# Loads spread over the attention, one bank of scores copied to SBUF for its maxima, and a new split of the quantization

## The diff under test

- The loads of x move one chunk's 512 tokens so that each partition reads one row of 2 KB (its four tokens lie side by side in memory; the stores likewise). Only chunks 0 to 3 of x and 0 to 2 of the context are loaded ahead of the halves; of the rest one load goes out in each half, after that half's placing copies, and the late weights in half 9.
- ScalarE copies the fourth bank of the scores to SBUF. VectorE takes the maxima of banks 0 and 1, of bank 2, and of the copy; TensorE's turned scores wait for the first two and the copy.
- Of x, VectorE scales and rounds chunk 0, ScalarE scales chunk 1 (VectorE rounds it), and GpSimd scales and rounds the other six.
- Of the hidden values, VectorE scales the first two units, ScalarE seven, and GpSimd scales and rounds unit 4; VectorE's order of rounding and finishing is written out.

```diff
@@ -51,8 +51,7 @@
     NH = 2 * NCH
     UP = [(0, 1, 0), (1, 1, 0)] + [(0, 2, m) for m in range(1, MC)] + [(f, 2, m) for f in (2, 4, 6) for m in range(MC)]
-    BY_DVE = 2
-    H_SCALER = ("dve",) + 3 * ("act",) + ("pool",) + 5 * ("act",)
+    H_SCALER = ("dve", "dve", "act", "act", "pool") + 5 * ("act",)
     UP_BANK = [0, 1] + [2 * (k % 4) for k in range(1, len(UP) - 1)]
...
+        s_copy = sb("s_copy", [P, CH])
...
-        x_tiles = x.rearrange("(t p) d -> p t d", p=P)
-        out_tiles = out.rearrange("(t p) d -> p t d", p=P)
+        x_tiles = x.rearrange("(c p t) d -> p c t d", p=P, t=TPC)
+        out_tiles = out.rearrange("(c p t) d -> p c t d", p=P, t=TPC)
...
@@ -234,7 +240,7 @@
         @block.sync
         def _(sp):
             def load_x(c):
-                sp.dma_start(tiles_of(res, c), tiles_of(x_tiles, c)).then_inc(x_loaded[c], 16)
+                sp.dma_start(tiles_of(res, c), x_tiles[:, c, :, :]).then_inc(x_loaded[c], 16)
             def load_c(c):
                 sp.dma_start(cT[c], ctxT[:, c * CH:(c + 1) * CH]).then_inc(c_loaded[c], 16)
@@ -245,9 +251,7 @@
             load_x(1)
             load_c(1)
             sp.dma_start(mid_sb[:, :], mid).then_inc(mid_loaded, 16)
-            for c in range(2, 4):
-                load_x(c)
-                load_c(c)
+            load_x(2)
             def place(n, c, lanes_placed=range(LANES)):
                 u = c % 2
@@ -257,18 +261,25 @@
             sp.wait_ge(masks_zeroed, 3)
             place(Q, 0, (2, 3))
-            for c in range(4, NCH):
-                load_x(c)
-                load_c(c)
-            sp.dma_start(late_sb[:, :], late).then_inc(late_loaded, 16)
+            load_c(2)
+            load_x(3)
             for i in range(NH):
                 n, c = roped_in(i)
                 if c < NCH:
                     place(n, c)
+                later = (i + 7) // 2 if i % 2 else (i + 6) // 2
+                if later < NCH:
+                    if i % 2:
+                        load_x(later)
+                    else:
+                        load_c(later)
+                elif i == 9:
+                    sp.dma_start(late_sb[:, :], late).then_inc(late_loaded, 16)
             for u in range(len(UNITS)):
                 sp.wait_ge(y_ready, u + 1)
-                sp.dma_start(unit_tiles(out_tiles, u), unit_tiles(res, u)).then_inc(y_stored, 16)
+                c, first, count = UNITS[u]
+                sp.dma_start(out_tiles[:, c, first:first + count, :], unit_tiles(res, u)).then_inc(y_stored, 16)
             sp.wait_ge(y_stored, 16 * len(UNITS))
@@ -334,6 +345,7 @@
                 c, u = i // 2, i // 2 % 2
                 pe.wait_ge(mask_placed[Q][u], 16 * LANES * (c // 2 + 1))
                 pe.wait_ge(max_done, 2 * i + 2)
+                pe.wait_ge(s_copied, i + 1)
                 for t, e, b in batches(i)[2 * part:2 * part + 2]:
                     for h in range(2):
                         for g in range(GROUPS):
@@ -516,7 +528,8 @@
                 first, count, m = UP[k]
                 if UP_BANK[k] == 4:
                     pe.wait_ge(xnT_copied, NCH)
-                pe.wait_ge(q_dve, first + count)
+                pe.wait_ge(q_dve, min(first + count, 2))
+                wait(pe, q_pool, first + count - 2)
                 wait(pe, h_ready, UP_FREE[k])
                 for x in range(count):
                     mm = nc.tensor.matmul(bank[UP_BANK[k] + x], w1q[:, m * P:(m + 1) * P], xqT[:, first + x, :], start=True,
...
@@ -609,10 +625,17 @@
             mask(K, 3)
             mask(Q, 0)
             mask(Q, 1)
+            act.wait_ge(s_done, 1)
+            nc.scalar.activation(s_copy[:, :], bank[3], ACT.Copy).then_inc(s_copied, 1)
             normalise(1, range(TPC))
             place_v(0, 6)
             bias_turned(K, 1)
             take_x(1, 4)
+
+            def copy_scores(i):
+                act.wait_ge(s_done, i + 1)
+                wait(act, last_max, i)
+                nc.scalar.activation(s_copy[:, :], bank[3], ACT.Copy).then_inc(s_copied, 1)
             def copy_xnT(c):
                 act.wait_ge(xnT_psum, c + 1)
@@ -634,6 +657,8 @@
                                          scale=SCALE).then_inc(exp_done, 1)
                 if i + 1 < NH and roped_in(i + 1)[1] < NCH:
                     bias_turned(*roped_in(i + 1))
+                if i + 1 < NH:
+                    copy_scores(i + 1)
                 c = ahead(i)
                 if c >= NCH:
                     copy_xnT(turned_early(i) + 1)
@@ -669,6 +694,8 @@
             copy_xnT(NCH - 1)
             act.wait_ge(scale_step, NH + 1)
             nc.scalar.activation(s1[:, :], sx[:, :], ACT.Copy, scale=wscale[:, 0:1]).then_inc(x_scaled, 1)
+            act.wait_ge(scale_step, NH + 2)
+            nc.scalar.activation(x_int[:, 1, :], flat_tiles(xn2, 1), ACT.Copy, scale=inv_x[:, 0:1]).then_inc(z_act, 1)
             act.wait_ge(x_scaled, 1)
             nc.scalar.activation(b1s[:, :], b1_sb, ACT.Copy, scale=s1[:, 0:1]).then_inc(x_scaled, 1)
             act.wait_ge(x_scaled, 2)
...
@@ -766,26 +794,32 @@
             moments2_of(NH - 2)
             rstd2_of(NH - 1)
-            def scale_x(c):
+            def quantize_x(c):
                 pool.wait_ge(xnT_copied, c + 1)
                 nc.gpsimd.tensor_scalar(x_int[:, c, :], flat_tiles(xn2, c), inv_x[:, 0:1], 0.0, ALU.mult,
                                         ALU.add).then_inc(z_pool, 1)
+                pool.wait_ge(z_pool, c - 1)
+                nc.gpsimd.tensor_scalar(xqT[:, c, :], x_int[:, c, :], 1.0, 0.0, ALU.mult, ALU.add).then_inc(q_pool, 1)
             pool.wait_ge(scale_step, NH + 2)
-            for c in range(BY_DVE, NCH):
-                scale_x(c)
-
-            def scale_h(u):
+            pool.wait_ge(q_dve, 1)
+            for c in range(2, NCH):
+                quantize_x(c)
+
+            def quantize_h(u):
                 c = UNITS[u][0]
-                pool.wait_ge(hq_ready, u - 3)
                 for m in range(MC):
-                    nc.gpsimd.tensor_scalar(h_int[:, u % 4, m, unit_tokens(u)], hidden[:, m, c, unit_tokens(u)], inv_h[:, 0:1],
-                                            0.0, ALU.mult, ALU.add).then_inc(zh_pool, 1)
+                    nc.gpsimd.tensor_scalar(x_int[:, m, :], hidden[:, m, c, :], inv_h[:, 0:1], 0.0, ALU.mult,
+                                            ALU.add).then_inc(zh_pool, 1)
+                pool.wait_ge(o_psum, u - 3)
+                for m in range(MC):
+                    pool.wait_ge(zh_pool, m + 1)
+                    nc.gpsimd.tensor_scalar(hq[u % 4][:, m, :], x_int[:, m, :], 1.0, 0.0, ALU.mult, ALU.add).then_inc(hq_pool, 1)
             pool.wait_ge(h_scaled, 1)
             for u in range(len(UNITS)):
                 if H_SCALER[u] == "pool":
-                    scale_h(u)
+                    quantize_h(u)
         @block.vector
@@ -835,11 +869,15 @@
             def row_max(i):
                 dve.wait_ge(s_done, i + 1)
                 wait(dve, split_done, i - 1)
-                for g in range(0, GROUPS, 2):
-                    nc.vector.tensor_reduce(nmx[i % 2][:, g:g + 2, :].rearrange("p g x -> p (g x)"),
-                                            scores[:, g:g + 2, :].rearrange("p g (x k) -> p (g x) k", k=SEQ),
+                for first, end in ((0, 2), (2, 3)):
+                    nc.vector.tensor_reduce(nmx[i % 2][:, first:end, :].rearrange("p g x -> p (g x)"),
+                                            scores[:, first:end, :].rearrange("p g (x k) -> p (g x) k", k=SEQ),
                                             X, ALU.max, negate=True).then_inc(max_done, 1)
+                dve.wait_ge(s_copied, i + 1)
+                nc.vector.tensor_reduce(nmx[i % 2][:, 3, :], s_copy[:, :].rearrange("p (x k) -> p x k", k=SEQ),
+                                        X, ALU.max, negate=True).then_inc(last_max, 1)
                 dve.wait_ge(max_done, 2 * i + 2)
+                dve.wait_ge(last_max, i + 1)
                 wait(dve, mT_psum, i - 1)
                 nc.vector.tensor_reduce(nmx_parts[i % 2][:, :, 0:8], nmx[i % 2][:, :, :].unsqueeze(3), X, ALU.max).then_inc(hi_done, 1)
                 dve.wait_ge(hi_done, i + 1)
@@ -1042,14 +1080,12 @@
             nc.vector.reciprocal(inv_x[:, :], sx[:, :]).then_inc(scale_step, 1)
             dve.wait_ge(scale_step, NH + 2)
-            def round_x(c):
-                if c < BY_DVE:
-                    dve.wait_ge(xnT_copied, c + 1)
-                    nc.vector.tensor_scalar(x_int[:, c, :], flat_tiles(xn2, c), inv_x[:, 0:1], None, ALU.mult).then_inc(z_dve, 1)
-                    dve.wait_ge(z_dve, c + 1)
-                else:
-                    dve.wait_ge(z_pool, c - BY_DVE + 1)
-                nc.vector.tensor_copy(xqT[:, c, :], x_int[:, c, :]).then_inc(q_dve, 1)
+            dve.wait_ge(xnT_copied, 1)
+            nc.vector.tensor_scalar(x_int[:, 0, :], flat_tiles(xn2, 0), inv_x[:, 0:1], None, ALU.mult).then_inc(z_dve, 1)
```

(65 more changed lines are left out.)

## The computation

```python
x = x + xattn(layernorm(x), ctx, ctx)     # rope on q and k, softmax, Wo, biases
x = x + ffn(layernorm(x))

def quant(x):                             # one scale for the whole tensor
    scale = maximum(max(abs(x)), 1e-6) / 127
    return round(x / scale), scale
def qlinear(x, w, b):
    xq, sx = quant(x); wq, sw = quant(w)
    return (xq @ wq.T + b) * (sw * sx)
ffn = lambda x: qlinear(gelu(qlinear(x, w1, b1)), w2, b2)
```

## The kernel as it stood

| | |
|---|---|
| time, median of 3 | 196.92 us |
| the profiled execution's own time | 197.2 us |
| its span in the profile | 195.4 us |
| busy TensorE (PE), VectorE (DVE), ScalarE (ACT), GpSimd (POOL) | 163.3, 165.2, 129.6, 93.7 us |
| maxima of the scores, line 839, 32 of 128x1024 | 1219 ns each |
| exponentials, line 632, 32 of 128x1024 | 1021 ns each |
| maxima of the hidden values, line 1057, 17 | 18.5 us in all |
| load of x, 8 of 256 KB; last stores, 4 of 128 KB | 6.4 us; 2.2 us to landing |

### Profiler output for the unedited kernel

The page is one execution under the profiler, slowest core; times in us unless marked ns, Lnnn a source line. Parts: engine busy times, 40 slices in busy tenths (PEclk is TensorE's granted clock), DMA queues, the critical chain, the costliest instruction groups (busy, mean ns, idle before and its releaser), DMA issues.

```text
span 195.4 us, 8257 instructions
## 1 busy us (share of the span) xinstructions
PE 163.3 (84%) x3482; PEld 112.8 (58%) x3483; DVE 165.2 (85%) x426; ACT 129.6 (66%) x194; POOL 93.7 (48%) x151
## 2 busy tenths in 40 slices
PE   7678959999999999999899999998986385348990
PEld 2235635876777677587577676786764121014880
DVE  4999870798899899999987989999887999986892
ACT  8459844466947758658568646756366599947970
POOL 3281990556875876676686464525051810005100
PEclk9999995899999999999999999999996579965597
DMA  5933881010110110101101101000000000000266
GB/s 175 304 99 96 243 303 54 3 57 31 33 57 7 56 43 17 57 18 42 57 17 44 59 3 57 32 34 3 3 3 2 0 0 0 3 0 0 84 174 175
DMA packets 12885, 11.95 MB, mean 61 GB/s; under 512 B 1392, under 2 KB 9584, under 8 KB 12848
## 3 DMA queue, kind: packets, MB, share of 16 engines
q1 hardware_dynamic: 12848, 11.42, 18.2%
HBM read 5.51 MB, written 2.10 MB: 39 GB/s over the span
## 4 chain that ended last, share of the span: by engine, by line
PE 46%; DVE 32%; issue 9%; ACT 8%; DMA 2%; ACTq 1%; POOL 1%; DVEq 0%
DVE hmax L1057 9%; PE banks L373 8%; PE banks L340 8%; PE banks L327 7%; PE banks L288 6%; DVE nmx L839 6%; ACT xn L681 4%; PE banks L391 3%; PE banks L307 3%; PE banks L385 3%; PE banks L359 2%; DVE stats L796 2%; DMA res<-in_x 2%; PE banks L296 1%; DVE res L1095 1%
## 5 line engine op out<-in xcount | busy, mean ns | idle before, releaser
L839 DVE TENSOR_REDUCE nmx<-banks 128x16 f32<-128x1024 f32 x32 | 37.7, 1219 | 6.9 <-PE banks L327 6.9
L632 ACT ACTIVATE hidden<-banks 128x1024 f32<-128x1024 f32 x32 | 31.0, 1021 | 11.6 <-PE banks L359 11.6
L373 PEld LDWEIGHTS banks<-v_blk,hidden 128*64 128x64 f32 x960 | 29.2, 138 | 5.8 <-issue 5.8
L373 PE MATMUL banks<-v_blk,hidden 128*64 128x18 f32 x960 | 30.7, 212 | 0.0
L340 PE MATMUL banks<-hidden,rows_k 32*64 32x128 f32 x1024 | 23.5, 285 | 5.3 <-issue 2.3
L340 PEld LDWEIGHTS banks<-hidden,rows_k 32*64 32x64 f32 x1024 | 15.6, 133 | 9.5 <-issue 7.6
L327 PE MATMUL banks<-hidden,rows_q 32*64 32x256 f32 x512 | 18.0, 386 | 1.6 <-DVE rows_q L822 1.2
L664 ACT ACTIVATE hidden<-banks,b1s,s 128x1024 f32<-128x1024 f32 (+1 forms) x17 | 18.1, 1183 | 1.9 <-remote 1.2
L628 ACT ACTIVATE mT<-banks 128x128 bf16<-128x128 f32 x16 | 4.4, 277 | 22.4 <-PE banks L351 22.4
L1057 DVE TENSOR_REDUCE hmax<-hidden 128x1 f32<-128x1024 f32 (+1 forms) x17 | 18.5, 1147 | 0.4 <-ACT hidden L664 0.4
L721 POOL TENSOR_TENSOR by_sink<-turnedk,early_sb 128x512 f32<-128x512 f32 x8 | 10.2, 1273 | 14.9 <-ACT turnedk L566 14.9
(11 more groups left out here) (141 smaller groups left out, 357.7 us busy)
## 6 DMA issues: line engine op xcount, KB each, us to landing
res<-in_x SPq DMA_DIRECT2D x8, 256.0 KB, 6.4
hidden<-in_ctxT SPq DMA_DIRECT2D x8, 256.0 KB, 6.6
hidden<-rows_q SPq DMA_DIRECT2D x30, 64.0 KB, 2.3
hidden<-rows_k SPq DMA_DIRECT2D x28, 64.0 KB, 2.4
out<-res SPq DMA_DIRECT2D x6, 256.0 KB, 2.6
late_sb<-in_late SPq DMA_DIRECT2D x1, 578.0 KB, 8.6
out<-res SPq DMA_DIRECT2D x4, 128.0 KB, 2.2
mid_sb<-in_mid SPq DMA_DIRECT2D x1, 384.5 KB, 6.5
```

The lines of the kernel that those rows point to most:

```text
L373: mm = nc.tensor.matmul(bank[6][e * SEQ:(e + 1) * SEQ, (t * PAIRS + j) * VC:(t * PAIRS + j + 1) * VC], probs[i % 2][:, j // 2, j % 2, t, e ...
L632: nc.scalar.activation(probs[i % 2][:, g:g + 2, :, :, :, :].rearrange("p g s t e q -> p (g s t e q)"), scores[:, g:g + 2, :].rearrange("p ...
L839: nc.vector.tensor_reduce(nmx[i % 2][:, g:g + 2, :].rearrange("p g x -> p (g x)"), scores[:, g:g + 2, :].rearrange("p g (x k) -> p (g x) k ...
```

## Measured

New time over old: 0.9736, so faster.

The kernel after took 191.83 us (median of 4 runs, 191.03 to 192.26), the kernel before 196.93 us beside it: a ratio of 0.9736, 95% interval 0.9694 to 0.9777. The profiled execution took 191.03 us, with a span of 189.2 us against 195.4 us.

The account below looks back on a forecast made before the run. It saw three stages with different limits: TensorE's stall and low clock early, VectorE's chain in steady halves, VectorE's maxima in the feed-forward part. Its terms summed to minus 5.6 us, giving 191.3 us, between 188.5 and 195.5.

Parts of the forecast that it names:

- The stall and the lower clock: First attention halves: spreading the loads gives back TensorE's 2.29 us standstill and about 2 us of low clock, minus 4 us.
- ScalarE's copy ahead of the placing of v in the first halves: First halves, near 24 us: the 0.6 us copy comes ahead of normalisation and placing v on the chain, plus 0.8 us.
- The steady halves: Attention's steady halves: little won, TensorE waits for VectorE's residual, the copy uses up ScalarE's idle time; plus 0.5 over all halves.
- The first load in longer rows: Start of the kernel: the first load, in longer rows, saves 0.3 us.
- The maxima of the hidden values: Feed-forward part: VectorE's maxima, without casts between them, end near 173.1 us instead of 175.1, minus 1.9 us.
- The last scaling and rounding: After the second scale: ScalarE's 12.70 us lose one 1 us activation, but VectorE is nearly full; minus 0.5 us.
- The stores: Output stores in longer rows save 0.2 us.
- The way in which it was to end slower: Attention: stall has another cause and stays, copy delays exponentials 0.35 us in each of 16 halves; 200.4 us; slower 0.09.

## Review

### Why the prediction was right

The forecast was 191.3 us and 191.83 were measured. **The main cause is that the loads no longer come in one burst: the order of the loads alone took the kernel from 196.83 to 192.64 us.** A burst of 2.6 MB held up the transfer that brings TensorE its instructions: a packet of the instruction queue that began at 23.60 us with the loads spread began at 26.90 us with the burst, TensorE stood still for 2.29 us in the midst of a block of matmuls, and then ran at the lower of its two clocks (1.2 GHz, granted clock 0.50 from 30 to 35 us). Put into half 6 of the kernel after, the same burst made a stall of 2.35 us there, and half 9 came 4.0 us later. The two stalls lie 2,816 of TensorE's recorded instructions and 11 packets apart, exactly 256 instructions to a packet. With the rows of 2 KB alone, the loads still early, the stall stayed (2.73 us).

The forecast was a sum, and its terms stand like this:

- The stall and the lower clock, forecast at minus 4. The cause, the traffic of the loads, was right, though the forecast did not say by what path it stops TensorE. In its own stretch the term was too small: with late loads alone the time from half 1's scores to half 2's fell by 5.09 us, 2.29 of stall and 2.8 of low clock, of which about 2 had been counted. That kernel as a whole gained 4.19 us; its 13 steady halves took 0.60 us longer in the profile, and why is not shown.
- ScalarE's copy ahead of the placing of v in the first halves, forecast at plus 0.8. Right in place, too small: without the copy the first two halves took 16.08 us and with it 17.25, so 1.17 us; against the kernel that copies from half 2 on (15.85) it is 1.40. In one of the three profiled executions with all copies the lower clock followed the wait that the copy makes for TensorE, and half 2 started another 1.1 us later; in the three without the first copies it did not. Stall and copy together were forecast at minus 3.2 and gave minus 3.69 in the first profiled execution, minus 2.51 in the one with the lower clock.
- The steady halves, forecast at plus 0.5 because of the same copy. Wrong in sign, though small: 13 halves took 100.80 us before, 100.63 after, and 100.96 after the change without the copy; over all profiles 100.49 to 100.63 with the copy in them and 100.80 to 101.40 without. That TensorE would wait for VectorE's residual instead was right (0.50 us in place of 0.28), but the copy and its wait fitted into ScalarE's idle time there and made nothing late.
- The first load in longer rows, minus 0.3: the first scores came 0.21 us sooner. That this is the longer rows is not shown: with the late loads alone, in short rows, they came 0.19 us sooner, with the long rows alone 0.24.
- The maxima of the hidden values, forecast at minus 1.9: 1.30 measured. They do end the stage, in one unbroken row of fifteen, 1.13 us each. The size was off because the first long one was put too early: counted back from the forecast end at 173.1 us by fifteen of them, it was to begin 4.0 us after the first scale's reciprocal; it began 4.65 us after it, 5.55 before, a gain of 0.9 us; the rest is the casts that no longer stand between the maxima. GpSimd needed 1.4 us for a chunk and was never waited for.
- The last scaling and rounding, minus 0.5: 0.11 measured. ScalarE's part fell from 12.70 to 11.66 us as forecast, but VectorE, with one more scaling, one rounding fewer and the same sums, took 14.85 us where it had 14.96. Before, it stood 2.4 us in this stage waiting for ScalarE; after, it waits 1.4 us for TensorE, and its own work is 0.9 us longer. The scaling that it took over lasted 1.18 us and its first rounding 0.80 us, both while GpSimd worked (171.45 to 178.74 us); before, these forms took 0.75 and 0.45 us. Whether GpSimd slows them is open: the first scaling, mostly beside it too, took 0.75 us, and no run tests it.
- The stores, minus 0.2: 0.59 in the profiled execution, and 1.37 with the long rows alone (3.79 to 2.42 us behind VectorE's last instruction); the other kernels with long rows lie between.

So the closeness of the sum is in part luck: the stall was worth a microsecond more in its stretch than was counted, the copy cost more at the start and nothing later, the feed-forward part gave less and the stores more. The median stands 5.1 us below the kernel before while the first profiled execution stands 6.2 below; the kernel after ran between 190.3 and 192.6 us, and its two profiled executions differ by the clock in the early halves.

The way in which it was to end slower, a stall with another cause and a copy that delays every half by 0.35 us, did not come: the stall went with the burst, and only the first two halves paid for the copy. Leaving the copy out of these two took the kernel to 188.79 us, where the kernel after took 191.67 on the same chip; of these 2.9 us the profiles show 1.4 to 2.6 in the first two halves.

### What to carry to other kernels

An engine that stands still inside a block of its own instructions, with no wait in the trace, may lack instructions: look when the instruction queue's packets begin and end, and spread loads that nobody needs yet over the kernel. Work added to an engine that has idle time on average is paid for where that engine leads the chain, here in the first two halves; look at the start by itself before adding it to all halves. When a stall goes, count the slower clock behind it too: here it was worth more than the stall.

### What the runs showed of the hardware that was not expected

An instruction packet 3.3 us late is enough to stop TensorE for 2.29 us, and TensorE goes on only some 1.5 us after the packet's end. The packet lasts from 26.90 to 27.95 us in the kernel before, and TensorE goes on at 29.40; from 27.16 to 28.12, then 29.61 us, in the kernel with the long rows alone (a stall of 2.73 us); from 81.56 to 82.48, then 83.94 us, in the kernel with a burst in half 6 (2.35 us). By the Trainium skill's page "Runtime: NRT & Kernel Launch", section "Instruction fetch mechanics", the next block is fetched while the current one runs, and the cost is mostly hidden; beside a burst of 2.6 MB the trace doesn't agree.

Taking a maximum from SBUF was no faster for VectorE than from PSUM: 0.676 us on average for the 512 columns of the copy, and 0.681 us for the 512 of the third bank, read from PSUM in the same kernel.
